# A pre-norm transformer layer on one core: stacks turned by float32r products, a new order of the first loads, four buffers of rounded FFN tiles, and the last rests and the last sum on VectorE

## The chip, the cores and the metric

One core of a Trainium2 chip runs the whole program. The metric is the device time of one execution in microseconds, and the time of a kernel is the median over its runs.

## What is computed

```python
x = x + attn(layernorm(x), Wq, bq, Wk, bk, Wv, bv, Wo, bo)   # x: (1, 1024, 256), 16 heads of 16, rope, causal softmax
h = layernorm(x)
q8 = lambda w: w.astype(float8_e4m3fn).astype(float32)
gate, up = silu((h @ q8(gate_w)) * gate_scale), (h @ q8(up_w)) * up_scale      # 256 -> 768
x = x + ((gate * up) @ q8(down_w)) * down_scale                              # 768 -> 256
```

Everything is float32. The kernel keeps that accuracy with float32r products (a rounded float32 that TensorE takes in fewer passes): a value is cut into a rounded part ("high", h) and the rest ("low", l), and products of both parts are added.

## The kernel before

The sequence has T = 8 tiles of 128 rows in NC = 2 chunks of TC = 4 tiles. Five engines each run a list of steps, and they meet through semaphores. The lists come from `plan_steps` (line 287): each step has an engine, a cost in ns and the steps that it needs, and the class `Plan` (line 128) places them greedily; among the steps that can start within `PATIENCE` of the first, the one with the highest urgency goes first, and the table `FAVOUR` (line 29) adds a number to the urgency, eight numbers for eight parts of each kind's steps. So table and costs decide the order of every queue, and which PSUM bank a step gets. Within an engine the order is then fixed, and every step that waits holds up all behind it.

The stages, by the names of the steps:

- Weights: `turn_w` (L1156, TensorE) transposes Wq, Wk, Wv, Wo; `w_copy` (L840, ScalarE) rounds, `w_low` (L958, VectorE) makes the rest. The biases are rounded by `bias_high` and `bias_low`. While loads are under way, TensorE also runs products of zeros (L1144, table `WARM_UP`).
- Each tile t: `stats`, `mean`, `eps`, `power` (GpSimd), `xn` give the normalised tile; `turn_xn` (L1163) transposes it, `xn_copy`/`xn_low` cut it. `qk` (L1171) is the four 512-column main products of queries and keys, `qk_low` (L1176, L1180) the rests and the bias, `v` (L1186, L1188) the values. `qk_copy` (L853, ScalarE) takes them out of PSUM. `rope` (L767, L771, GpSimd; the cosine product of four tiles on VectorE, L979) and `rope_sum` (L989, VectorE) rotate; `high` (L870) and `low` (L776 on GpSimd, L993 on VectorE) cut the result into `parts`. `turn_stack` (L1197) transposes `parts` in 32 groups of four, four groups a tile, and `stack_act`/`stack_dve` (L874, L996) copy them to `q_stack` and `k_stack`, rounded.
- First pass over the scores, eight units u of (chunk, four heads): `set_mask` (L1210) puts the causal mask into PSUM, `max` (L1226) the scores on it, and `taken` (L1028, VectorE) takes row maxima from PSUM, up to 1024 columns at a time. `neg`, `shift` (L1234), `shift_copy` and a DMA `shift_in` write the negated maximum as two more rows of `q_stack`.
- Second pass: `score` (L1246), `exp` (L883, ScalarE), a causal `mask` (L799, GpSimd), `pv` (L1263), then `o_copy`, `turn_o`, `norm`.
- Projection and second norm: `turn_attn` (L1278), `attn_copy`, `attn_low`, `project` (L1285), `resid`, `stats2` to `xn2`, `turn_xn2` (L1291), `xh`/`xl`.
- Weights of the FFN are rounded to fp8 in 14 pieces: `raw` (DMA), `exponent` and `magic` (VectorE), `round` (GpSimd, L782, L784), `check` (VectorE), `rounded` (GpSimd, L789). gate 0 waits for all 14.
- FFN, six column tiles a chunk: `gate`, `up` (L1303), `tanh`, `gated`, `fuse` (L1100), `fh` (L920, ScalarE, the rounded part), `fl` (L807, GpSimd, the rest), `down` (L1314, eight 256-column products), then `scaled` (L1107, VectorE, two halves a chunk), `out` (L813, GpSimd) and `store`.

The buffers fh and fl are double; `fh` n waits for `down` n-2.

## Time and profile before

| | us |
|---|---|
| median of 3 runs | 227.06 (226.72 to 227.51) |
| the profiled execution | 227.67 |
| its span, first to last instruction | 225.9 |
| TensorE busy | 206.1 (91%) |
| VectorE busy | 178.8 (79%) |
| ScalarE busy | 142.7 (63%) |
| GpSimd busy | 122.7 (54%) |
| mean granted TensorE clock | 0.974 of full speed |

Busy time of TensorE counts a product until its result is written, so a product that stands alone counts longer than one in a row of products: 91% is no distance from the peak. The difference between execution and span is launch and end.

### The profile page before, as it was taken

Reading aid. Unit: us, or ns where it says so; the run is one execution under the profiler, and the core shown is the slowest. Engines: PE = TensorE matmul, PEld = TensorE weight load, DVE = VectorE, ACT = ScalarE, POOL = GpSimd, SP = SyncE. Lnnn points to the kernel's source line nnn. Section 1 sums busy time; section 2 is a strip of 40 time slices with the busy share of each in tenths; the row PEclk is TensorE's granted clock in tenths of the full one; section 3 lists DMA queues with packets and bytes.
Section 4 is the critical chain, followed back from the end, with each engine's and each line's share of the span. In section 5 each row is a group of like instructions: output and inputs, shape, how many; then the busy total and the mean of one; then the engine's idle time right before and its main releaser. Section 6 shows DMA issues by size and latency. Waiting matters only on the chain.

```text
span 225.9 us, 4561 instructions
## 1 busy us (share of the span) xinstructions
PE 206.1 (91%) x1584; PEld 128.3 (57%) x1584; DVE 178.8 (79%) x311; ACT 142.7 (63%) x233; POOL 122.7 (54%) x147
## 2 busy tenths in 40 slices
PE   7799999999889988999889999899999999999970
PEld 2488778767535534544334444453353589888960
DVE  6869994799996999999998998899364189846711
ACT  2746779654544686676775678688899653554420
POOL 3159978901112479787185106646758335266654
PEclk9999999999967999999999999999999999999995
DMA  5910000000200000111101100011020000001002
GB/s 191 270 16 4 0 1 3 0 0 5 73 0 4 3 3 1 39 38 36 39 0 38 38 0 6 5 44 42 8 51 1 0 3 0 0 0 61 34 0 93
DMA packets 9825, 6.51 MB, mean 29 GB/s; under 512 B 4231, under 2 KB 9741, under 8 KB 9805
## 3 DMA queue, kind: packets, MB, share of 16 engines
q1 hardware_dynamic: 8048, 5.58, 8.9%
q10 hardware_dynamic: 1756, 0.66, 1.1%
q8 instruction: 13, 0.21, 0.4%
q14 instruction: 8, 0.06, 0.1%
HBM read 5.06 MB, written 1.05 MB: 27 GB/s over the span
## 4 chain that ended last, share of the span: by engine, by line
PE 47%; DVE 29%; POOL 8%; issue 7%; DMA 3%; ACT 3%; ACTq 1%; POOLq 1%; DVEq 0%
DVE maxes L1028 21%; PE ps L1263 10%; PE ps L1303 10%; PE ps L1246 7%; POOL qk_sin L771 5%; PE ps L1226 4%; PE ps L1314 3%; PE ps L1285 3%; DMA w_in<-in_L_attn_Wv_dram 3%; PE ps L1171 2%; PE ps L1197 2%; PE ps L1234 2%; DVE w_work L1003 1%; DVE w_work L1009 1%; ACT probs L883 1%
## 5 line engine op out<-in xcount | busy, mean ns | idle before, releaser
L883 ACT ACTIVATE probs<-ps 128x1024 f32<-128x1024 f32 (+3 forms) x96 | 74.4, 814 | 26.2 <-PE ps L1246 22.6
L1028 DVE TENSOR_REDUCE maxes<-ps 128x2 f32<-128x1024 f32 (+2 forms) x80 | 85.4, 1111 | 5.5 <-PE ps L1226 5.1
L1263 PE MATMUL ps<-probs,v_ones 128*32 128x512 f32 (+3 forms) x384 | 42.0, 514 | 0.1
L1246 PE MATMUL ps<-q_stack,k_stack 50*128 50x512 f32 (+3 forms) x192 | 38.3, 403 | 4.0 <-DVE maxes L1028 2.6
L1226 PE MATMUL ps<-k_stack,q_stack 48*128 48x512 f32 (+3 forms) x192 | 37.8, 411 | 1.6 <-DVE maxes L1028 0.7
L799 POOL TENSOR_SCALAR_AFFINE_SELECT probs<-probs 128x512 f32<-128x512 f32 x32 | 20.5, 642 | 30.6 <-ACT probs L883 30.3
L1246 PEld LDWEIGHTS ps<-q_stack,k_stack 50*128 50x128 f32 x192 | 19.0, 185 | 27.5 <-ACT probs L883 15.4
L1226 PEld LDWEIGHTS ps<-k_stack,q_stack 48*128 48x128 f32 x192 | 18.5, 190 | 12.1 <-ACT probs L883 4.5
L807 POOL TENSOR_TENSOR fl<-fuse,fh 128x512 fp32r<-128x512 f32 x12 | 15.4, 1287 | 14.4 <-ACT fh L920 14.4
L1197 PE MATMUL ps<-ident_sb,parts 128*128 128x128 f32 x128 | 19.5, 278 | 0.1
L771 POOL TENSOR_TENSOR qk_sin<-w_work,sin_sb 128x256 f32<-128x256 f32 x16 | 17.5, 1121 | 3.6 <-ACT w_work L853 3.6
L782 POOL TENSOR_TENSOR w_work<-w_work 128x384 f32<-128x384 f32 (+1 forms) x14 | 12.5, 891 | 9.8 <-DVE w_work L1009 9.8
L1210 PE MATMUL ps<-mask_bf,ident_bf 64*128 64x128 bf16 (+1 forms) x192 | 15.8, 240 | 2.1 <-DVE maxes L1028 1.8
L1197 PEld LDWEIGHTS ps<-ident_sb,parts 128*128 128x128 f32 x128 | 14.6, 141 | 3.5 <-issue 1.1
L1263 PEld LDWEIGHTS ps<-probs,v_ones 128*32 128x32 f32 x384 | 7.9, 109 | 11.5 <-issue 7.2
L914 ACT ACTIVATE tanh_sb<-ps,half_gate 128x512 f32<-128x512 f32 x12 | 8.3, 691 | 9.2 <-PE ps L1303 8.7
L1210 PEld LDWEIGHTS ps<-mask_bf,ident_bf 64*128 64x128 bf16 x192 | 6.2, 94 | 13.4 <-DVE maxes L1028 6.2
L784 POOL TENSOR_TENSOR w_work<-w_work 128x384 f32<-128x384 f32 (+1 forms) x14 | 12.6, 901 | 1.1
L1314 PE MATMUL ps<-w_down,fh 128*128 128x256 f32 x48 | 12.2, 288 | 1.0 <-POOL fl L807 1.0
L920 ACT CAST fh<-fuse 128x512 fp32r<-128x512 f32 x12 | 7.5, 624 | 7.6 <-PE ps L1314 5.5
L874 ACT CAST k_stack<-ps 128x512 fp32r<-128x512 f32 x16 | 9.3, 586 | 4.5 <-PE ps L1197 4.3
L1314 PE MATMUL ps<-w_down,fl 128*128 128x256 f32 x48 | 11.9, 281 | 0.0
(109 smaller groups left out, 377.9 us busy)
## 6 DMA issues: line engine op xcount, KB each, us to landing
out_dram<-out_sb SPq DMA_DIRECT2D x4, 256.0 KB, 2.1
w_work<-in_L_ffn_gate_w_dram SPq DMA_DIRECT2D x4, 192.0 KB, 2.3
w_work<-in_L_ffn_up_w_dram SPq DMA_DIRECT2D x4, 192.0 KB, 2.3
w_work<-in_L_ffn_down_w_dram SPq DMA_DIRECT2D x6, 128.0 KB, 2.0
x_sb<-in_L_attn_x_dram SPq DMA_DIRECT2D x1, 512.0 KB, 5.8
x_sb<-in_L_attn_x_dram SPq DMA_DIRECT2D x2, 128.0 KB, 3.3
w_in<-in_L_attn_Wk_dram ACTq DMA_DIRECT2D x1, 256.0 KB, 4.2
w_in<-in_L_attn_Wq_dram SPq DMA_DIRECT2D x1, 256.0 KB, 3.9
```

Of the source, the lines that this page charges most:

```text
L771: last = nc.gpsimd.tensor_tensor(o[:, :, :, a], v[:, :, :, 1 - a], s[:, :, a].unsqueeze(1).to_broadcast([P, 2 * H, D // 2]), ALU.mult)
L799: nc.gpsimd.affine_select(out=block_, in_=block_, compare_op=ALU.is_ge, fill=0.0, base=0, pattern=[[0, G], [1, P]], channel_multiplier=-1) ...
L807: nc.gpsimd.tensor_tensor(fl[:, n % 2, :], fuse[:, n % 2, :], fh[:, n % 2, :].bitcast(fp32), ALU.subtract).then_inc(fl_ready, 1)
L883: nc.scalar.activation(probs[:, k % PROBS, 2 * pair:2 * pair + 2, q0:C], ps[:, b0:b1 + 1:b1 - b0, q0:C], ACT.Exp, scale=SCALE).then_inc(ex ...
L1028: nc.vector.reduce_max(maxes[:, u % 2, k0 // C, col:col + 2 * ni].rearrange("p (i b) -> p b i", b=2), ps[:, bank:bank + 2, 0:ni * w].rearr ...
L1197: last = nc.tensor.transpose(ps[:, bank[0], h * P:(h + 1) * P], parts[:, t % 2, b // 2, 2 * i:2 * i + 2, :].rearrange("p h r -> p (h r)"). ...
L1210: nc.tensor.matmul(ps[:, o, 0:ni * w].rearrange("p (i w) -> p i w", i=ni)[:, :, w - P:w], ident_bf[mine, s, :], mask_bf[mine, s, :].unsque ...
L1226: last = nc.tensor.matmul(ps[:, bank[a], i * w:(i + 1) * w], half(q_stack, g, h, STACK)[:, t * P:(t + 1) * P], half(k_stack, g, h, STACK)[ ...
L1246: last = nc.tensor.matmul(ps[:, bank[i], q0:C], half(k_stack, g, h, ROWS)[:, j * P:(j + 1) * P], half(q_stack, g, h, ROWS)[:, c * C + q0:( ...
L1263: last = nc.tensor.matmul(ps[32 * h:32 * h + 32, o, q0:C], v_ones[:, j, (g * G + h) * (D + 1):(g * G + h) * (D + 1) + 32], probs[:, k % PR ...
L1303: last = nc.tensor.matmul(ps[:, bank[0], :], w[:, k, it * P:(it + 1) * P], xs[:, k, :], start=(k == 0 and a == 0), stop=(k == EK - 1 and a ...
L1314: last = nc.tensor.matmul(ps[:, o[i // 2], (i % 2) * E:(i % 2 + 1) * E], fs[:, n % 2, i * P:(i + 1) * P], w_down[:, it, :], start=(it == 0 ...
```

## The change

- `turn_stack`: the four transpositions of a group become ordinary products of `parts` (as float32r, a value that is already rounded) with `ident_r`, an identity rounded to float32r. ScalarE makes `ident_r`, and the two bf16 identities, inside `mask_copy` and no longer at its start; the first group waits for it.
- First loads: Wv moves from ScalarE's queue to SyncE's, ahead of the last x load; the rope tables of chunk 0 move from ScalarE's queue to SyncE's, behind the mask; each bias is loaded by one DMA for both rows; `down_bc` is loaded before the last weight piece, with waits of its own, and lies in memory used earlier by others. The preset of `v_ones` writes only the columns that nothing else writes.
- `fh` and `fl` have F_AHEAD = 4 buffers; `fh` n waits for `down` n-4. `fl` 10 and 11 and the last `out` run on VectorE. `down` counts in two halves, so that `scaled` of the first half waits for its own half only. `fl_of` and `fl_done` (new) give the operands of a rest and the semaphore and count that tell it is made, GpSimd's or VectorE's.
- `PATIENCE`, all of `FAVOUR` and some costs are others, so every queue has another order.

```diff
 PATIENCE = {
-    'gpsimd': 1500, 'scalar': 200, 'stay': 500, 'sync': 400, 'tensor': 100, 'vector': 100,
+    'gpsimd': 100, 'scalar': 50, 'stay': 500, 'sync': 50, 'tensor': 100, 'vector': 100,
 }
 FAVOUR = {
...
-    'turn_stack': (-1921, -5000, -1000, -40000, 3000, 300, -80000, -20000),
+    'turn_stack': (1000, -3000, 0, 40000, 1000, 300, -300, 49500),
...
-WARM_UP = {("turn_w", 0): 8, ("turn_w", 1): 1, ("turn_xn", 1): 5, ("qk", 0): 2}
+OUT_BY_DVE = [3]
+FL_BY_DVE = [10, 11]
+F_AHEAD = 4
+
+WARM_UP = {("turn_w", 0): 8, ("turn_w", 1): 2, ("turn_xn", 1): 4, ("qk", 0): 2}
...
-            p.add(("turn_stack", n), "tensor", 437.0, [("low_dve" if t in LOW_BY_DVE else "low", t), at("turn_stack", n - 1)], banks=1)
+            p.add(("turn_stack", n), "tensor", 250.0, [("low_dve" if t in LOW_BY_DVE else "low", t), at("turn_stack", n - 1), ("mask_copy", 0)], banks=1)
...
-    p.add(("mask_copy", 0), "scalar", 300.0, [("mask_in", 0)])
+    p.add(("mask_copy", 0), "scalar", 1250.0, [("mask_in", 0)])
...
-        p.add(("fuse", n), "vector", 665.0, [("up", n), ("gated", n), at("fl", n - 2)], frees=("up", n))
-        p.add(("fh", n), "scalar", 522.0, [("fuse", n), at("down", n - 2)])
-        p.add(("fl", n), "gpsimd", 1235.0, [("fh", n)])
-        p.add(("down", n), "tensor", 953.0, [("fl", n), at("scaled", 2 * c - 1) if it == 0 else None],
+        p.add(("fuse", n), "vector", 665.0, [("up", n), ("gated", n), at("fl_dve" if n - 2 in FL_BY_DVE else "fl", n - 2)], frees=("up", n))
+        p.add(("fh", n), "scalar", 522.0, [("fuse", n), at("down", n - F_AHEAD)])
+        fl = ("fl_dve" if n in FL_BY_DVE else "fl", n)
+        p.add(fl, "vector" if n in FL_BY_DVE else "gpsimd", 600.0 if n in FL_BY_DVE else 1235.0, [("fh", n)])
+        p.add(("down", n), "tensor", 953.0, [fl, at("scaled", 2 * c - 1) if it == 0 else None],
...
-            p.add(("out", k), "gpsimd", 1225.0, [("scaled", k), at("store", k - 2)])
-            p.add(("store", k), "sync", 372.0, [("out", k)], late=1900.0)
+            if k in OUT_BY_DVE:
+                p.add(("out_dve", k), "vector", 605.0, [("scaled", k), at("store", k - 2)])
+            else:
+                p.add(("out", k), "gpsimd", 1225.0, [("scaled", k), at("store", k - 2)])
+            p.add(("store", k), "sync", 372.0, [("out_dve" if k in OUT_BY_DVE else "out", k)], late=1900.0)
...
+        ident_r = sb("ident_r", [P, P], fp32r)
...
-        down_bc = sb("down_bc", [P, E])
...
-        fh = sb("fh", [P, 2, C], fp32r)
-        fl = sb("fl", [P, 2, C], fp32r)
+        fh = sb("fh", [P, F_AHEAD, C], fp32r)
+        fl = sb("fl", [P, F_AHEAD, C], fp32r)
+        down_bc = sb("down_bc", [P, E])
...
+            load_w(2)
             load_x(3)
 
             sp.dma_start(causal_sb[:, 0, :], causal[:, C - P:C]).then_inc(mask_in, 16)
             for b in range(2):
                 sp.dma_start(causal_sb[HALF * b:HALF * (b + 1), 1, :],
                              causal[HALF * (1 - b):HALF * (2 - b), C - P:C]).then_inc(mask_in, 16)
-            for table, sb_table in ((cos_t, cos_sb), (sin_t, sin_sb)):
-                load_rope(sp, table, sb_table, 1)
+            for c in range(NC):
+                for table, sb_table in ((cos_t, cos_sb), (sin_t, sin_sb)):
+                    load_rope(sp, table, sb_table, c)
             load_w(3)
             sp.dma_start(bo_bc[:, :], bo.rearrange("(a n) -> a n", a=1).to_broadcast([P, E])).then_inc(bo_in, 16)
...
                         sp.wait_ge(rope_cos_done, len(COS_BY_DVE))
+                    if n == len(weight_pieces) - 1:
+
+                        sp.wait_ge(stack_turned, 4 * T)
+                        sp.wait_ge(v_done, T)
+                        sp.dma_start(down_bc[:, :], down_scale.rearrange("(a n) -> a n", a=1).to_broadcast([P, E])).then_inc(down_in, 16)
                     if n >= 2:
...
             act.dma_start(w_in[:, 1, :, :], Wk.rearrange("(b p) e -> p b e", p=P)).then_inc(qkv_w_in[1], 16)
             for i, b in enumerate((bq, bk, bv)):
-                for r in BIAS_ROWS:
-                    act.dma_start(bias_raw[r:r + 1, i * E:(i + 1) * E], b.rearrange("(a n) -> a n", a=1)).then_inc(bias_in, 16)
-            act.dma_start(w_in[:, 2, :, :], Wv.rearrange("(b p) e -> p b e", p=P)).then_inc(qkv_w_in[2], 16)
+                act.dma_start(bias_raw[BIAS_ROWS[0]:BIAS_ROWS[1] + 1:BIAS_ROWS[1] - BIAS_ROWS[0], i * E:(i + 1) * E],
+                              b.rearrange("(a n) -> a n", a=1).to_broadcast([2, E])).then_inc(bias_in, 16)
             act.wait_ge(warm_set, 1)
             nc.scalar.activation(exp_of_zero[:, :], warm[0:1, 0:1], ACT.Exp)
-            for table, sb_table in ((cos_t, cos_sb), (sin_t, sin_sb)):
-                load_rope(act, table, sb_table, 0)
-            act.wait_ge(ident_in, 16)
-            nc.scalar.copy(ident_bf[:, 0, :], ident_sb[:, :])
-            for b in range(2):
-                last = nc.scalar.copy(ident_bf[:, 1, HALF * b:HALF * (b + 1)], ident_sb[:, HALF * (1 - b):HALF * (2 - b)])
-            last.then_inc(ident_ready, 1)
             for step in order["scalar"]:
                 kind, n = step[:2]
                 if kind == "mask_copy":
+                    act.wait_ge(ident_in, 16)
+                    nc.scalar.copy(ident_r[:, :], ident_sb[:, :])
+                    nc.scalar.copy(ident_bf[:, 0, :], ident_sb[:, :])
+                    for b in range(2):
+                        last = nc.scalar.copy(ident_bf[:, 1, HALF * b:HALF * (b + 1)], ident_sb[:, HALF * (1 - b):HALF * (2 - b)])
+                    last.then_inc(ident_ready, 1)
                     act.wait_ge(mask_in, 48)
                     nc.scalar.copy(mask_bf[:, :, :], causal_sb).then_inc(mask_set, 1)
                 elif kind == "w_copy":
                     act.wait_ge(w_turned, n + 1)
                     nc.scalar.copy(weights_of(n, 0), turned_weights(n)).then_inc(w_copied, 1)
                 elif kind == "bias_high":
-                    act.wait_ge(bias_in, 96)
+                    act.wait_ge(bias_in, 48)
                     act.wait_ge(ones_set, 1)
                     for r, dst in zip(BIAS_ROWS, (bias_rows, bias_cut)):
                         last = nc.scalar.copy(dst[r:r + 1, :], bias_raw[r:r + 1, :])
...
                                          scale=half_gate[:, it:it + 1]).then_inc(tanh_done, 1)
                 elif kind == "fh":
                     act.wait_ge(fuse_done, n + 1)
-                    if n >= 2:
-                        act.wait_ge(down_done, n - 1)
-                    nc.scalar.copy(fh[:, n % 2, :], fuse[:, n % 2, :]).then_inc(fh_ready, 1)
+                    if n >= F_AHEAD:
+                        act.wait_ge(down_done, 2 * (n - F_AHEAD + 1))
+                    nc.scalar.copy(fh[:, n % F_AHEAD, :], fuse[:, n % 2, :]).then_inc(fh_ready, 1)
 
         @block.vector
         def _(dve):
...
             nc.vector.memset(bias_rows[:, :].bitcast(fp32), 0.0).then_inc(ones_set, 1)
-            nc.vector.memset(v_ones[:, :, :], 1.0).then_inc(v_pads_set, 1)
+            nc.vector.memset(v_ones[:, :, 0:H * (D + 1)].rearrange("p t (h r) -> p t h r", r=D + 1)[:, :, :, D:D + 1], 1.0)
+            nc.vector.memset(v_ones[:, :, H * (D + 1):], 1.0).then_inc(v_pads_set, 1)
             for step in order["vector"]:
                 kind, n = step[:2]
...
                     if n >= 2:
-                        dve.wait_ge(fl_ready, n - 1)
+                        dve.wait_ge(*fl_done(n - 2))
                     nc.vector.scalar_tensor_tensor(fuse[:, n % 2, :], gated[:, n % 2, :], half_gu[:, it:it + 1],
                                                    ps[:, banks_of["up", n][0], :], ALU.mult, ALU.mult).then_inc(fuse_done, 1)
                 elif kind == "scaled":
                     c, b = divmod(n, 2)
-                    dve.wait_ge(down_done, FK * (c + 1))
+                    if n == 0:
+                        dve.wait_ge(down_in, 16)
+
+                    dve.wait_ge(down_done, 2 * FK * (c + 1) - 1 + b)
                     if n >= 2:
                         dve.wait_ge(out_ready, n - 1)
                     nc.vector.tensor_tensor(scaled[:, b, :, :],
                                             ps[:, banks_of["down", FK * c][b], :].rearrange("p (t e) -> p t e", t=2),
                                             down_bc[:, :].unsqueeze(1).to_broadcast([P, 2, E]), ALU.mult).then_inc(scaled_done, 1)
+                elif kind == "fl_dve":
+                    dve.wait_ge(fh_ready, n + 1)
+                    nc.vector.tensor_tensor(*fl_of(n)).then_inc(fl_ready_dve, 1)
+                elif kind == "out_dve":
+                    dve.wait_ge(scaled_done, n + 1)
+                    if n >= 2:
+                        dve.wait_ge(stored[n - 2], 16)
+                    nc.vector.tensor_tensor(out_sb[:, n % 2, :, :], scaled[:, n % 2, :, :],
+                                            x_sb[:, 2 * n:2 * n + 2, :], ALU.add).then_inc(out_ready_dve, 1)
...
                         pe.wait_ge(pads_set, 1)
+                        pe.wait_ge(ident_ready, 1)
                     pe.wait_ge(*low_done(t))
                     for h in range(4):
                         i = 4 * (b % 2) + h
-                        last = nc.tensor.transpose(ps[:, bank[0], h * P:(h + 1) * P],
-                                                   parts[:, t % 2, b // 2, 2 * i:2 * i + 2, :].rearrange("p h r -> p (h r)").bitcast(fp32), ident_sb[:, :])
+
+                        last = nc.tensor.matmul(ps[:, bank[0], h * P:(h + 1) * P],
+                                                parts[:, t % 2, b // 2, 2 * i:2 * i + 2, :].rearrange("p h r -> p (h r)"),
+                                                ident_r[:, :], start=True, stop=True)
                     last.then_inc(stack_turned, 1)
                 elif kind == "set_mask":
                     u, m = step[1:]
...
                     c, it = divmod(n, FK)
                     o = banks_of["down", FK * c]
                     pe.wait_ge(fh_ready, n + 1)
-                    pe.wait_ge(fl_ready, n + 1)
+                    pe.wait_ge(*fl_done(n))
                     for i in range(TC):
                         for a, fs in enumerate((fh, fl)):
 
                             last = nc.tensor.matmul(ps[:, o[i // 2], (i % 2) * E:(i % 2 + 1) * E],
-                                                    fs[:, n % 2, i * P:(i + 1) * P], w_down[:, it, :],
+                                                    fs[:, n % F_AHEAD, i * P:(i + 1) * P], w_down[:, it, :],
                                                     start=(it == 0 and a == 0 and i % 2 == 0),
                                                     stop=(it == FK - 1 and a == 1), skip_group_check=True)
-                    last.then_inc(down_done, 1)
+                        if i % 2 == 1:
+                            last.then_inc(down_done, 1)
 
 
 # ---- launch: one core; inputs and outputs as the reference has them ----
```

Where the first maximum stands on TensorE, before (L1197 turns a group, L1186 and L1188 are values, L1210 sets the mask, L1226 are the scores):

```order
L1186 MATMUL ps<-w_t,xn_t 128x256 x6
L1188 MATMUL ps<-bias_rows,ones 128x256
L1197 MATMUL ps<-ident_sb,parts 128x128 x4
L1186 MATMUL ps<-w_t,xn_t 128x256 x6
L1188 MATMUL ps<-bias_rows,ones 128x256
L1197 MATMUL ps<-ident_sb,parts 128x128 x4
L1210 MATMUL ps<-mask_bf,ident_bf 128x256 x4
L1226 MATMUL ps<-k_stack,q_stack 128x128 x4
L1210 MATMUL ps<-mask_bf,ident_bf 128x2x128 x4
```

and in the changed kernel (L1238 turns, L1225 and L1227 are values, L1202 transposes a normalised tile, L1252 sets the mask, L1268 are the scores, L1210 are now the main products of queries and keys):

```order
L1225 MATMUL ps<-w_t,xn_t 128x256 x6
L1227 MATMUL ps<-bias_rows,ones 128x256
L1238 MATMUL ps<-ident_r,parts 128x128 x4
L1202 MATMUL ps<-ident_sb,w_work 128x128 x2
L1238 MATMUL ps<-ident_r,parts 128x128 x4
L1252 MATMUL ps<-mask_bf,ident_bf 128x256 x4
L1268 MATMUL ps<-k_stack,q_stack 128x128 x4
L1252 MATMUL ps<-mask_bf,ident_bf 128x2x128 x4
L1268 MATMUL ps<-k_stack,q_stack 128x256 x4
L1252 MATMUL ps<-mask_bf,ident_bf 128x128 x4
L1268 MATMUL ps<-k_stack,q_stack 128x384 x2
```

Before, all eight tiles are projected and 16 groups turned ahead of the first mask. Now six tiles are projected and twelve groups turned, and the projections of tiles 6 and 7 follow between later maxima.

The same place on VectorE, before (L993 and L962 make rests, L989 is a rope sum, L979 a cosine product, L1028 takes maxima):

```order
L993 TENSOR_TENSOR parts<-qk_rot,parts 128x2x16x16
L962 TENSOR_TENSOR xn_t<-ps,xn_t 128x256
L989 TENSOR_TENSOR qk_rot<-qk_cos,qk_sin 128x512
L979 TENSOR_TENSOR qk_cos<-w_work,cos_sb 128x512
L989 TENSOR_TENSOR qk_rot<-qk_cos,qk_sin 128x512
L1028 TENSOR_REDUCE maxes<-ps 128x2x2 x2
L1028 TENSOR_REDUCE maxes<-ps 128x2 x4
```

and now (L1020 and L989 make rests, L1016 is a rope sum, L1006 a cosine product, L981 normalises, L1055 takes maxima):

```order
L1023 CAST q_stack<-ps 128x4x128
L1016 TENSOR_TENSOR qk_rot<-qk_cos,qk_sin 128x512
L989 TENSOR_TENSOR xn_t<-ps,xn_t 128x256
L1055 TENSOR_REDUCE maxes<-ps 128x2x2 x2
L1055 TENSOR_REDUCE maxes<-ps 128x2 x2
L981 TENSOR_SCALAR w_work<-x_sb,mean_var,rstd 128x256
L1016 TENSOR_TENSOR qk_rot<-qk_cos,qk_sin 128x512
L1006 TENSOR_TENSOR qk_cos<-w_work,cos_sb 128x512
L1055 TENSOR_REDUCE maxes<-ps 128x2 x2
L1055 TENSOR_REDUCE maxes<-ps 128x2x2
L989 TENSOR_TENSOR xn_t<-ps,xn_t 128x256
L1016 TENSOR_TENSOR qk_rot<-qk_cos,qk_sin 128x512
```

Four maxima now stand ahead of the rope sums of tiles 5 and 6.

The end of VectorE's queue, before:

```order
L1090 SCALAR_TENSOR_TENSOR gated<-tanh_sb,ps 128x512
L1100 SCALAR_TENSOR_TENSOR fuse<-gated,half_gu,ps 128x512
L1090 SCALAR_TENSOR_TENSOR gated<-tanh_sb,ps 128x512
L1100 SCALAR_TENSOR_TENSOR fuse<-gated,half_gu,ps 128x512 x2
L1107 TENSOR_TENSOR scaled<-ps,down_bc 128x512 x2
```

and now:

```order
L1127 SCALAR_TENSOR_TENSOR fuse<-gated,half_gu,ps 128x512 x2
L1142 TENSOR_TENSOR fl<-fuse,fh 128x512
L1117 SCALAR_TENSOR_TENSOR gated<-tanh_sb,ps 128x512
L1127 SCALAR_TENSOR_TENSOR fuse<-gated,half_gu,ps 128x512
L1142 TENSOR_TENSOR fl<-fuse,fh 128x512
L1137 TENSOR_TENSOR scaled<-ps,down_bc 128x512 x2
L1147 TENSOR_TENSOR out_sb<-scaled,x_sb 128x512
```

The last two rests (L1142) and the last sum (L1147) are new on VectorE; GpSimd has nine and then one sum less.

## Rows read from the trace of the kernel before

**Rows 1.** The page, part 1: busy us, share of the span, instructions.

```profile
PE 206.1 (91%) x1584; PEld 128.3 (57%) x1584; DVE 178.8 (79%) x311; ACT 142.7 (63%) x233; POOL 122.7 (54%) x147
```

**Rows 2.** Windows: from:to, us; busy PE, PEld, DVE, ACT, POOL; granted clock, DMA, GB/s.

```profile
10.20:42.70 32.50, 31.48 (x216) 26.98 (x218) 25.43 (x52) 23.37 (x49) 26.38 (x26) 1.00 0.07 15
42.70:64.00 21.30, 19.20 (x202) 12.95 (x200) 21.23 (x28) 11.90 (x20) 4.71 (x5) 1.00 0.06 21
71.00:157.10 86.10, 80.91 (x701) 39.22 (x699) 80.14 (x121) 62.21 (x90) 49.34 (x62) 1.00 0.07 21
157.10:178.90 21.80, 21.07 (x177) 8.97 (x177) 10.66 (x31) 19.46 (x30) 14.80 (x22) 1.00 0.08 20
178.90:220.00 41.10, 39.67 (x236) 34.35 (x236) 26.59 (x57) 18.54 (x33) 20.32 (x18) 1.00 0.04 14
```

**Rows 3.** Timeline of VectorE: start, length, what, idle before it.

```profile
41.08 1.66 DVE L989 TENSOR_TENSOR qk_rot<-qk_cos,qk_sin 128x512 f32<-128x512 f32 x1 [2.93 <-POOL parts L776]
...
42.66 9.26 DVE L1028 TENSOR_REDUCE maxes<-ps 128x4 f32<-128x512 f32 x10
```

**Rows 4.** Chain of waits, timeline and DMA issues (KB, us to landing), to 14 us.

```profile
3.83 6.21 DMA w_in<-in_L_attn_Wv_dram
...
1.71 1.49 SPq L683 DMA_DIRECT2D x_sb<-in_L_attn_x_dram  x3
...
10.89 2.18 PE L1171 MATMUL ps<-w_t,xn_t 128*128 128x512 f32 x8
13.78 1.27 ACT L853 COPY w_work<-ps 128x512 f32<-128x512 f32 x2 [1.92 <-PE ps L1180]
...
x_sb<-in_L_attn_x_dram SPq DMA_DIRECT2D x1, 512.0 KB, 5.8
```

**Rows 5.** Chain of waits between 31 and 36 us: start, us, what.

```profile
32.36 0.44 PE ps L1197 x4
...
32.80 0.72 PE ps L1186 x6
...
34.73 0.93 PE ps L1171 x4
```

**Rows 6.** Groups by line: weight loads of a transposition and of float32r products.

```profile
L1197 PEld LDWEIGHTS ps<-ident_sb,parts 128*128 128x128 f32 x128 | 14.6, 141 | 3.5 <-issue 1.1 <-ACT k_stack L874 0.5 <-ACT v_ones L857 0.3
...
L1226 PEld LDWEIGHTS ps<-k_stack,q_stack 48*128 48x128 f32 x192 | 18.5, 190 | 12.1 <-ACT probs L883 4.5 <-DVE maxes L1028 3.3 <-issue 2.9
```

**Rows 7.** Timeline of TensorE in the FFN.

```profile
198.63 0.47 PE L1303 MATMUL ps<-xh,w_gate 128*128 128x512 f32 x1 [0.42 <-DVE xl L1082]
```

**Rows 8.** Timeline of the end, and one group by line: rests on VectorE.

```profile
215.53 0.28 PE L1314 MATMUL ps<-w_down,fh 128*128 128x256 f32 x1
...
217.42 1.27 POOL L807 TENSOR_TENSOR fl<-fuse,fh 128x512 fp32r<-128x512 f32 x1 [0.59 <-ACT fh L920]
...
220.06 1.29 DVE L1107 TENSOR_TENSOR scaled<-ps,down_bc 128x512 f32<-128x512 f32 x2 [3.58 <-PE ps L1314]
220.83 2.48 POOL L813 TENSOR_TENSOR out_sb<-scaled,x_sb 128x512 f32<-128x512 f32 x2 [2.14 <-DVE scaled L1107]
222.12 1.59 SPq L733 DMA_DIRECT2D out_dram<-out_sb  x2
...
L993 DVE TENSOR_TENSOR parts<-qk_rot,parts 128x512 fp32r<-128x512 f32 x4 | 2.9, 736 | 0.6 <-ACT parts L870 0.6
```

**Rows 9.** Windows around the low clock.

```profile
57.00:64.00 7.00, 5.48 (x61) 3.43 (x60) 7.00 (x9) 4.29 (x6) 0.64 (x1) 1.00 0.18 59
64.00:71.00 7.00, 6.77 (x35) 2.55 (x36) 6.12 (x9) 1.84 (x4) 1.90 (x2) 0.51 0.01 2
71.00:72.40 1.40, 1.40 (x12) 0.99 (x11) 0.00 (x0) 1.27 (x3) 0.00 (x0) 1.00 0.00 0
```

**Rows 10.** The last rounded weight piece and the thirteenth score of the last unit.

```profile
174.49 0.72 POOL L789 TENSOR_TENSOR w_down<-w_work 128x256 fp32r<-128x256 f32 x1
...
174.84 0.19 PEld L1246 LDWEIGHTS ps<-q_stack,k_stack 50*128 50x128 f32 x2 [0.17 <-issue]
```

172 lines of the change are left out of this document (91 added, 81 removed), and 14 rows, old and new, of the table FAVOUR.

## The prediction

> **What bounds the kernel now.** Read the stages first, then who waits in each. Over the whole span TensorE is busy 91% and VectorE 79% [rows 1], which names no bound; the table by stage does [rows 2]. From 10.2 to 42.7 us (projection, rope, turning) TensorE has work nearly all the time (31.5 of 32.5 us) while VectorE has 25.4. From 42.7 VectorE, taking maxima, is full: 21.2 of 21.3 us, then 80.1 of 86.1 up to 157.1. From 157.1 to 178.9 ScalarE has the most work that cannot overlap (19.5 of 21.8 us, the exponentials), and from 178.9 to 220 the FFN keeps TensorE at 39.7 of 41.1. So VectorE's 7.1 idle us before its first maximum are lost: what follows is its own queue, already full. The timeline of VectorE shows the largest piece: its sum for rope tile 6 waited 2.93 us for GpSimd's subtraction (L776), and behind it the first maximum began at 42.66 [rows 3].
>
> **Part 1, the start.** The first four 512-column products of the projection began at 10.89, because TensorE's queue had the turning of Wv in front, and Wv, issued at 3.83, took 6.21 us [rows 4]. Wv is now SyncE's fifth load. SyncE's three x loads are issued from 1.71 in 1.49 us, and the last of them, in whose place Wv stands, took 5.8 us [rows 4]: issued at 2.7, Wv lands by about 8.5, 1.5 us earlier. It is turned in 0.44, and tile 0 can start at 9.0. x for tiles 4 to 7 moves one issue back and is wanted only after 12 us. Then the order helps: main products, rests and bias of tile 0 now stand together, where two tiles' main products stood together before their rests; that is one group of four less in front, 0.93 us [rows 5]. Against this, ScalarE now rounds the biases ahead of the first weight copy, and the identity and mask between Wv's copy and tile 0's, and waits there for the mask: its last load is the fourth issue behind Wv's, so at 4.7 by 0.5 each, and with the same 5.8 lands at 10.5. The first chunk's rope tables move from ScalarE's queue to SyncE's, behind the mask: the sine table, two issues later, lands near 11.5, early enough for a copy that ends at 12.3. I take ScalarE's copy of tile 0 from 13.78 to 11.7 and TensorE 2.0 us earlier. The halved number of bias loads and the shorter preset of v_ones lie beside waits for x: nothing, and if x came sooner nothing still.
>
> **Part 2, maxima between the projections.** The new order puts the first mask and maximum behind the twelfth turned group instead of the sixteenth and in front of two tiles' projections. Per tile that moves 0.93 (main), 0.46+0.23 (rests and bias, as half and a fourth of 0.93), 0.72+0.12 (v) behind it; with four turned groups of 0.44 and one x transposition (0.22, two of the same products) this is 2 x 2.46 + 1.76 + 0.22 = 6.9 us of TensorE [rows 5]. The first maximum comes at about 42.7 - 6.9 - 2.0 = 33.8. Of VectorE's work, two rope sums, one cosine product, one normalisation and one rest then stand behind it, some 2.9 us, so its queue is ahead by 42.7 - 33.8 - 2.9 = 6.0 us. That is not all kept: the stretch 42.7 to 64 held 19.2 us of TensorE in 21.3 [rows 2]; 6.9 more in 21.3+2.9 overruns by 1.9, and mixing the shapes costs switches. **Gain 4.0** (between 0, if TensorE takes it all back, and 6.0). Other queues passed: on GpSimd rope tile 7 goes behind the subtractions of tiles 5 and 6, which VectorE waited for, and is itself needed only in the second chunk; SyncE loads down_bc late, behind products that are then long finished, and nothing waits for it before 200 us: nothing for both, and if that cover failed, one load of 5 us.
>
> **Part 3, the stacks.** 128 transpositions of float32 become float32r products, each with its own weight load. Now four take 0.44 us, 0.110 each. No row has 128 float32r columns against a fresh load on all rows. Bound from below: 512 columns take 0.93/4 = 0.232, 256 take 0.72/6 = 0.120, hence 0.056 for each 128 columns and 0.064 for 128. From above: 0.120, as for 256. I take 0.113, near the upper end, since a float32r load is recorded with 190 ns against 141 for a transposition's [rows 6] and four loads in a row cannot hide under products half as long. That is 128 x 0.003 = **0.4 us slower**, of which I count 0.3. The Trainium skill (TensorE: Matmul & The Clock Gate, LDWEIGHTS) puts a load of 128 columns at columns over 1.2, 107 ns, whatever the product; its section Back-to-back issue gap has 81 ns for a sustained pair at 128 columns. By the first the sum stays; by the second it would lose 128 x 0.029 = 3.7 us, an estimate.
>
> **Part 4, FFN up to its end.** gate 0, up 0 and gate 1 (3 x 0.93 = 2.8 us) now stand among the last exponentials, and the projections of tiles 2 and 3 (1.4 us) stand in front of the last maxima. The stretch 157.1 to 178.9 has TensorE at 21.1 of 21.8 already, but less 1.4 plus 2.8 overruns by 0.7 only: **gain 1.5** with friction (between -1 and 2.8). The four buffers of fh end the wait of 0.42 us at 198.63, where the last transposed tiles stood behind a rounding [rows 7]: **gain 0.4**.
>
> **Part 5, the tail.** Three down groups follow the last up product from 215.53, and end at about 220.0, just ahead of scaled (220.06); back to back they need 8 x 0.12 x 3 = 2.9, so 1.6 us is waiting (for fh and GpSimd's fl of 1.27) [rows 8]. Now a fourth group covers them, all four hanging behind the last up: the path through fuse and fh took 217.42 - 215.53 = 1.9 us, VectorE's subtraction takes 0.74 [rows 8], with handing over 2.8 against the cover of 2.9. **Gain 1.6**. Then VectorE scaled two halves (1.29) and GpSimd added both (2.48), ending at 223.3. Now the first half starts four products (0.47) sooner and VectorE adds the second in about 0.7: from 220.0, scaled at 220.9, added at 221.6, but SyncE issues one store after the other (1.59 for two, so about 0.4 each of work), leaving **1.3** of 1.7.
>
> **Sum.** -4.0 + 0.3 - 1.5 - 0.4 - 1.6 - 1.3 = -8.5 us. The profiled execution took 227.67 us (span 225.9), so 219.2 there; the median shown, 227.06, lies 0.6 below, so the forecast is **218.6 us**. About 0.3% (0.7 us) is what a measurement of this kernel can tell from no change.
>
> **The rivals.**
> A. The stacks run at the lower bound. TensorE loses 128 x 0.046 = 5.9 us; TensorE limits up to the first maximum (48 products, 2.2) and in the overrun (1.9), so 4 us more come off: 214.6. For it: products, unlike these transpositions, are a single pass in the 256- and 512-column rows. Against it: the loads [rows 6].
> B. The low clock goes. From 64 to 71 us the granted clock was 0.51 (1.2 GHz, the lower level), after seven us in which TensorE was busy 5.5 of 7, waiting on VectorE; VectorE then idled 0.9 of these seven and all 1.4 until 72.4 [rows 9]. With more of TensorE's work left there it may not fall: 2.3 us less, 216.3. The skill (same page, PE-mode transpose) says transpositions do not count as busy for the clock; then products would keep it up, giving this case. The trace speaks against it as the cause: the last groups of transpositions ran after 42.7 us, at a clock of 1.00 [rows 2], and the fall came only behind them.
> C. TensorE becomes the bound in the mixed stretch and returns all of part 2's gain; its shape changes cost what VectorE saved: 222.6. For it: the overrun above. Against it: in the seven us from 57 TensorE had 5.5 [rows 9], and the groups pushed back may go there.
> D. Slower. gate 0 waits for the fourteenth rounded weight piece, and eight scores stand behind it on TensorE, then exponentials on ScalarE. GpSimd wrote the last piece from 174.49; the score in front of which gate 0 now stands ran at 174.84 [rows 10]. Both move together, and each us of lateness is paid in full. It decides from 8.5 us late; at 10 us the time is 228.6. For it: VectorE's steps of the rounding stand behind steps that wait for TensorE; against it: the present margin is about zero, not minus eight.
> E. The edit does not do what it says: no, the order of the built program has the moves.
>
> **Chances.** Forecast 0.46, A 0.13, B 0.15, C 0.17, D 0.09. Range 213.5 to 224.5: below, A with part of B; above, C with part 4 gone (224.5). Faster 0.89 (all but D and a little of C), within 0.3% 0.03 (from both), slower 0.08.
>
> **What would show it.** VectorE's first maximum at 33 to 35 us; the copy of tile 0 at 11.5 to 12.5; weight loads of the stack products at about 190 ns and four of them in 0.44 to 0.48 (A: under 0.3); TensorE idle-free from last up to last down, at most 5 us from there to the end; gate 0 not waiting for a rounded piece over 1 us (D). The prediction is wrong if the first maximum comes after 38, or if VectorE idles over 8 us between it and the last.

## The result and the profile after

The changed kernel took **225.95 us** (median of 20 runs, 222.53 to 227.63) beside 226.85 us for the kernel before (20 runs, 225.84 to 227.79). The ratio of the two is 0.9895, 95% interval 0.9868 to 0.9921; it leaves out every run that is over 1.5% above the fastest of its kernel, which are 11 of the 20 runs of the changed kernel. Ten of these eleven have a mean granted clock of 0.967 or less, so 1% is what the change gives in the runs whose clock stayed up; the two medians differ by 0.4%. Forecast were 3.7%, and 225.95 lies outside the range that was given. The profiled execution took 226.35 us, its span 224.4.

The page's first part, in the columns of [rows 1]:

```profile
PE 206.0 (92%) x1584; PEld 130.7 (58%) x1584; DVE 178.8 (80%) x315; ACT 141.6 (63%) x234; POOL 117.9 (53%) x144
```

The same stages as in [rows 2], in the same columns:

```profile
10.20:42.70 32.50, 30.29 (x217) 26.28 (x218) 28.99 (x58) 23.48 (x53) 22.81 (x23) 1.00 0.08 14
42.70:64.00 21.30, 19.23 (x201) 15.08 (x200) 19.98 (x26) 13.89 (x26) 6.92 (x8) 1.00 0.00 2
71.00:157.10 86.10, 81.91 (x682) 39.35 (x674) 78.14 (x123) 58.75 (x82) 45.65 (x57) 0.92 0.07 20
157.10:178.90 21.80, 20.44 (x162) 8.65 (x162) 12.06 (x33) 18.98 (x30) 14.36 (x21) 1.00 0.09 26
178.90:220.00 41.10, 40.36 (x258) 34.13 (x250) 28.44 (x59) 18.06 (x34) 19.29 (x19) 1.00 0.04 14
```

VectorE, which idled 7.1 us before 42.7, now has 28.99 of these 32.5 us, 3.6 more. But from 71 to 157.1 TensorE's granted clock is 0.92 where it was 1.00, and VectorE has 78.14 us of work there instead of 80.14. The last maximum ends at 159.5 instead of 157.1. Only what comes behind it is shorter: 64.9 us to the end instead of 68.8.

**The start** is the first thing that went another way. The chain of waits (start, us, what):

```profile
3.40 4.78 DMA probs<-in_L_attn_bv_dram
...
8.21 0.83 ACT bias_rows L871
...
9.05 0.84 ACT probs L871
...
9.91 0.95 DVE bias_rows L998
...
10.89 0.42 DVE w_work L981
...
11.36 0.44 PE ps L1202 x2
...
12.66 1.14 PE ps L1210 x4
```

and the waits in two of these places, from the timeline (in brackets: idle time before, and what ended it):

```profile
8.21 0.83 ACT L871 CAST bias_rows<-probs 1x768 fp32r<-1x768 f32 x1 [2.80 <-DMA probs<-in_L_attn_bv_dram]
...
11.36 0.44 PE L1202 MATMUL ps<-ident_sb,w_work 128*128 128x128 f32 x2 [3.19 <-DVE w_work L981]
```

The biases, whose loads stand behind Wk's, landed at 8.2. ScalarE rounds them ahead of the first weight copy now, so it stood still for 2.80 us and then rounded for 1.7. VectorE's queue has the rest of the biases (L998) ahead of the second normalised tile (L981), and TensorE waited 3.2 us for that tile. The first main product starts at 12.65, not 10.89 as in [rows 4], and not at 9.0.

**The maxima.** VectorE, and in the last two lines what GpSimd did meanwhile (timelines; start, us, engine, what, idle before):

```profile
36.63 3.54 DVE L1055 TENSOR_REDUCE maxes<-ps 128x4 f32<-128x512 f32 x4
...
43.66 2.95 DVE L1055 TENSOR_REDUCE maxes<-ps 128x2 f32<-128x1024 f32 x3 [1.63 <-PE ps L1268]
...
50.32 1.20 DVE L1068 TENSOR_SCALAR neg_max<-maxes 128x16 fp32r<-128x16 f32 x1
51.56 1.20 DVE L1069 SCALAR_TENSOR_TENSOR neg_max<-maxes,neg_max 128x16 fp32r<-128x16 f32 x1
...
85.05 1.23 DVE L1055 TENSOR_REDUCE maxes<-ps 128x2 f32<-128x1024 f32 x1 [2.51 <-PE ps L1268]
...
50.21 1.29 POOL L805 TENSOR_TENSOR parts<-qk_rot,parts 128x512 fp32r<-128x512 f32 x1 [4.83 <-ACT parts L896]
51.46 1.27 POOL L796 TENSOR_TENSOR qk_cos<-w_work,cos_sb 128x512 f32<-128x512 f32 x1
```

The first maximum comes at 36.63 instead of 42.66 [rows 3]. At 50.32 two instructions of 16 columns, the negation of the first unit's maxima, take 1.20 us each, as long as GpSimd's two instructions run beside them. And VectorE waits for TensorE's scores, most of all where TensorE's clock is down (2.51 us at 85.05).

From the start of the first maximum to the end of the last, before and then in a repeat of the changed kernel at a mean clock of 0.981 ("unchanged2" below; windows, columns as above):

```profile
42.66:157.09 114.43, 106.91 (x938) 54.75 (x934) 107.53 (x157) 75.99 (x113) 55.99 (x69) 0.97 0.06 20
...
37.91:157.96 120.05, 112.56 (x1002) 62.52 (x1000) 111.98 (x168) 82.91 (x126) 62.78 (x77) 0.99 0.06 19
```

VectorE's work in this stretch grew by 4.4 us and its idle time from 6.9 to 8.1 us. In the profiled run of the changed kernel (36.63 to 159.49) the work is the same, 111.95 us, and the idle time is 10.9 us.

**The clock** (windows; columns as above):

```profile
76.00:80.00 4.00, 3.14 (x22) 1.96 (x22) 4.00 (x6) 3.02 (x4) 1.09 (x2) 0.75 0.02 4
80.00:84.00 4.00, 3.56 (x20) 0.88 (x18) 2.54 (x4) 0.47 (x1) 0.64 (x1) 0.50 0.00 0
...
88.00:92.00 4.00, 3.09 (x32) 1.86 (x32) 3.86 (x5) 3.21 (x5) 2.89 (x4) 0.96 0.00 0
92.00:96.00 4.00, 4.00 (x22) 0.94 (x20) 3.93 (x7) 0.98 (x2) 1.92 (x4) 0.50 0.00 0
```

Twice TensorE was busy only 3.1 of 4 us and the clock fell to 0.50 there or right behind (1.2 GHz of 2.4); in [rows 9] it fell once. Such a stretch does not settle it: in this same run TensorE was busy 2.94 us from 58 to 62, and the clock stayed at 1.00 behind; in the run "unchanged" it was busy 3.06 us in these four, and the clock was at 0.56 from 62 to 66.

**The end:**

```profile
215.41 0.28 PE L1356 MATMUL ps<-w_down,fh 128*128 128x256 f32 x1
...
218.96 1.29 DVE L1137 TENSOR_TENSOR scaled<-ps,down_bc 128x512 f32<-128x512 f32 x2 [1.20 <-PE ps L1356]
...
219.11 0.28 PE L1356 MATMUL ps<-w_down,fl 128*128 128x256 f32 x1
...
219.73 1.26 POOL L841 TENSOR_TENSOR out_sb<-scaled,x_sb 128x512 f32<-128x512 f32 x1 [5.60 <-DVE scaled L1137]
220.28 1.26 DVE L1147 TENSOR_TENSOR out_sb<-scaled,x_sb 128x512 f32<-128x512 f32 x1
221.01 0.92 SPq L762 DMA_DIRECT2D out_dram<-out_sb  x2
```

TensorE runs without a gap from the last up product through four down groups. From the start of the last down product to the end are 5.3 us instead of 6.2.

### The profile page after: what moved, and what is told of

Same layout as the page of the kernel before. It is cut to its first block, busy times and chain, and to the rows that moved or that the text cites. A ratio compares the mean times of both kernels' runs of the same rounds, so it can differ in the third digit from the quotient of the medians.

```text
span 224.4 us, 4562 instructions
## 1 busy us (share of the span) xinstructions
PE 206.0 (92%) x1584; PEld 130.7 (58%) x1584; DVE 178.8 (80%) x315; ACT 141.6 (63%) x234; POOL 117.9 (53%) x144
## 4 chain that ended last, share of the span: by engine, by line
PE 69%; DVE 17%; issue 5%; ACT 4%; DMA 2%; ACTq 1%; DVEq 0%
PE ps L1305 14%; DVE maxes L1055 10%; PE ps L1345 10%; PE ps L1288 9%; PE ps L1268 7%; PE ps L1238 5%; PE ps L1356 5%; PE ps L1210 3%; ACT probs L909 3%; PE ps L1252 3%; PE ps L1327 3%; PE ps L1225 2%; DMA probs<-in_L_attn_bv_dram 2%; PE ps L1311 2%; PE ps L1215 2%
## 5 line engine op out<-in xcount | busy, mean ns | idle before, releaser
L1055 DVE TENSOR_REDUCE maxes<-ps 128x2 f32<-128x1024 f32 (+2 forms) x80 | 85.3, 1108 | 9.1 <-PE ps L1268 8.7
L1305 PE MATMUL ps<-probs,v_ones 128*32 128x512 f32 (+3 forms) x384 | 43.3, 531 | 0.4 <-ACT probs L909 0.4
L828 POOL TENSOR_SCALAR_AFFINE_SELECT probs<-probs 128x512 f32<-128x512 f32 x32 | 21.1, 659 | 35.4 <-ACT probs L909 35.4
L1268 PE MATMUL ps<-k_stack,q_stack 48*128 48x512 f32 (+3 forms) x192 | 37.6, 419 | 1.2 <-DVE maxes L1055 0.9
L1288 PEld LDWEIGHTS ps<-q_stack,k_stack 50*128 50x128 f32 x192 | 19.8, 192 | 30.2 <-ACT probs L909 15.4
L1268 PEld LDWEIGHTS ps<-k_stack,q_stack 48*128 48x128 f32 x192 | 18.6, 195 | 9.9 <-DVE maxes L1055 4.3
L1238 PE MATMUL ps<-ident_r,parts 128*128 128x128 f32 x128 | 19.2, 275 | 1.0 <-DVE parts L1020 0.9
L1238 PEld LDWEIGHTS ps<-ident_r,parts 128*128 128x128 f32 x128 | 17.2, 191 | 4.1 <-issue 2.5
L836 POOL TENSOR_TENSOR fl<-fuse,fh 128x512 fp32r<-128x512 f32 x10 | 13.0, 1305 | 12.4 <-ACT fh L946 12.4
L1252 PE MATMUL ps<-mask_bf,ident_bf 64*128 64x128 bf16 (+1 forms) x192 | 16.1, 245 | 2.1 <-ACT probs L909 1.3
L800 POOL TENSOR_TENSOR qk_sin<-w_work,sin_sb 128x256 f32<-128x256 f32 x16 | 16.2, 1035 | 2.1 <-ACT w_work L879 2.1
L1117 DVE SCALAR_TENSOR_TENSOR gated<-tanh_sb,ps 128x512 f32<-128x512 f32 x12 | 8.2, 686 | 10.2 <-ACT tanh_sb L940 10.2
L1252 PEld LDWEIGHTS ps<-mask_bf,ident_bf 64*128 64x128 bf16 x192 | 6.1, 97 | 9.7 <-ACT probs L909 3.6
```

The costliest lines, as they stand in the source:

```text
L800: last = nc.gpsimd.tensor_tensor(o[:, :, :, a], v[:, :, :, 1 - a], s[:, :, a].unsqueeze(1).to_broadcast([P, 2 * H, D // 2]), ALU.mult)
L828: nc.gpsimd.affine_select(out=block_, in_=block_, compare_op=ALU.is_ge, fill=0.0, base=0, pattern=[[0, G], [1, P]], channel_multiplier=-1) ...
L836: nc.gpsimd.tensor_tensor(*fl_of(n)).then_inc(fl_ready, 1)
L1055: nc.vector.reduce_max(maxes[:, u % 2, k0 // C, col:col + 2 * ni].rearrange("p (i b) -> p b i", b=2), ps[:, bank:bank + 2, 0:ni * w].rearr ...
L1238: last = nc.tensor.matmul(ps[:, bank[0], h * P:(h + 1) * P], parts[:, t % 2, b // 2, 2 * i:2 * i + 2, :].rearrange("p h r -> p (h r)"), id ...
L1252: nc.tensor.matmul(ps[:, o, 0:ni * w].rearrange("p (i w) -> p i w", i=ni)[:, :, w - P:w], ident_bf[mine, s, :], mask_bf[mine, s, :].unsque ...
```

## Experiments

Each was timed beside the kernel before; where two edits are compared, it is by kernels that were timed together or by runs of the same granted clock. Timed together were unchanged, bias_late, transposed and tail_gpsimd; bias_first, filled and old_order; neg_early and both; three, two_buffers and unchanged2. Kernels with intervals that overlap are not told apart by their ratios. The table gives the median and lowest time, the ratio to the kernel before with its interval, and from each profile the clock, the start of the first main product and of the first maximum, the end of the last maximum, and the span.

| kernel | median, lowest us | ratio | clock | product | first max | last max | span |
|---|---|---|---|---|---|---|---|
| before | 226.85, 225.84 | 1 | 0.974 | 10.89 | 42.66 | 157.09 | 225.9 |
| changed | 225.95, 222.53 | 0.9895 (0.9868 to 0.9921) | 0.963 | 12.65 | 36.63 | 159.49 | 224.4 |
| unchanged | 225.06, 223.55 | 0.9921 (0.9884 to 0.9958) | 0.965 | 12.42 | 37.25 | 160.13 | 225.1 |
| unchanged2 | 225.33, 222.88 | 0.9909 (0.9875 to 0.9943) | 0.981 | 12.69 | 37.91 | 157.96 | 222.9 |
| bias_late | 223.85, 221.76 | 0.9858 (0.9799 to 0.9917) | 0.963 | 9.43 | 35.15 | 157.95 | 222.8 |
| bias_first | 226.96, 224.80 | 0.9981 (0.9949 to 1.0014) | 0.973 | 13.59 | 37.41 | 157.99 | 222.8 |
| transposed | 224.90, 224.08 | 0.9933 (0.9898 to 0.9969) | 0.981 | 12.53 | 37.74 | 157.79 | 222.7 |
| tail_gpsimd | 226.42, 225.33 | 0.9983 (0.9951 to 1.0015) | 0.978 | 12.32 | 37.53 | 157.51 | 223.6 |
| filled | 226.00, 224.25 | 0.9954 (0.9917 to 0.9991) | 0.979 | 12.23 | 37.26 | 157.31 | 222.2 |
| old_order | 224.08, 223.56 | 0.9872 (0.9832 to 0.9912) | 0.985 | 9.94 | 41.71 | 154.87 | 222.0 |
| neg_early | 222.66, 222.11 | 0.9834 (0.9784 to 0.9884) | 0.987 | 12.80 | 36.77 | 155.34 | 220.2 |
| both | 223.33, 220.94 | 0.9803 (0.9751 to 0.9855) | 0.972 | 8.87 | 34.71 | 156.40 | 221.3 |
| three | 222.44, 219.79 | 0.9773 (0.9713 to 0.9833) | 0.974 | 9.35 | 34.83 | 155.30 | 220.2 |
| two_buffers | 231.22, 230.80 | 1.0196 (1.0155 to 1.0236) | 0.974 | 12.68 | 37.67 | 157.61 | 229.0 |

**unchanged, unchanged2.** No edit.

> The changed kernel once more, nothing edited. In its profile TensorE's clock is down twice (near 78 to 85 us and 91 to 98 us), where the kernel before has one such stretch (64 to 71). Theory 1 (each stretch at half clock costs about 2 us, and their number differs from run to run): times fall in groups, near 222.6 us with a mean granted clock of 0.987, near 224.7 with 0.980 and near 226.5 with 0.965. Theory 2 (the number of stretches is fixed by the program's order): every run has two, and this profile shows the falls at the same places within 1 us.

> The changed kernel again, unedited, on the chip of these runs. Expected: 224.5 to 226.0 us as the median, 222.6 in a run whose granted clock is 0.987, and three quarters of the runs under 0.985.

Theory 1. The first profile has the clock down near 62 to 69 us and 83 to 87, the second near 81 to 85; in the changed kernel's own it was 78 to 85 and 92 to 99. Both repeats also have a fall at the start that the first profile has not, right behind TensorE's wait for the biases. Windows of unchanged2:

```profile
10.00:12.00 2.00, 0.59 (x5) 0.60 (x6) 1.97 (x4) 1.42 (x4) 0.00 (x0) 1.00 0.80 195
12.00:16.00 4.00, 4.00 (x13) 2.85 (x12) 3.85 (x13) 2.03 (x8) 1.11 (x2) 0.61 0.15 1
```

Seven of the nine profiles in which TensorE waits about 3 us there (in bias_first for Wk, else for the biases) have that fall (not the changed kernel's own, not neg_early), and none of the five without the wait: before, old_order, bias_late, both, three. Over the 44 runs of this kernel the time goes with the mean granted clock: 20 runs at 0.956 to 0.967 have a median of 226.75 us, 8 at 0.972 to 0.974 have 225.2, 13 at 0.980 or 0.981 have 224.62, and three at 0.987 or 0.988 have 222.5 to 222.9. The kernel before, in the 81 runs timed beside the experiments, has 227.6 at 0.974 or 0.975 (24 runs), 227.2 at 0.980 or 0.981 (10), and four runs above 0.99 at 225.0 to 225.2. So at a like clock the change is worth 2.4 to 2.6 us. The mean clock over all runs is 0.972 for the changed kernel and 0.976 for the one before (without one run of 246.05 us at a clock of 0.752): more falls take a part of it back.

**bias_late.**

```diff
+    put_behind("scalar", ("bias_high", 0), ("w_copy", 1))
+    put_behind("vector", ("bias_low", 0), ("w_low", 1))
```

> ScalarE rounds the biases behind the second weight copy, not ahead of the first, and VectorE makes their rest behind the rests of Wk; nothing else is moved. Theory 1 (the start was lost because ScalarE waited 2.80 us for the biases and then rounded them for 1.7 with the weights behind): the first main product of the projection starts at 9.5 to 10 us instead of 12.65, ScalarE's copy of tile 0 at about 11.8 instead of 14.52, the first maximum at 33.8 to 34.5 instead of 36.63, and the time falls by about 2.5 us. Theory 2 (the rest of the kernel is bound by TensorE, not by VectorE's queue): the first maximum moves as above, but the time falls by under 1 us.

TensorE's timeline at the start:

```profile
9.43 1.16 PE L1217 MATMUL ps<-w_t,xn_t 128*128 128x512 f32 x4
...
11.42 0.73 PE L1222 MATMUL ps<-w_t,xn_t 128*128 128x512 f32 x2 [0.83 <-DVE xn_t L996]
```

The product came at 9.43 as expected, and then the rests waited 0.83 us, since bias_low still stood ahead of the first tile's rest on VectorE. Of the 3.2 us, the first maximum got 1.5 to 2.8 (35.15, against 36.63, 37.25 and 37.91; the last two with the early fall of the clock), and the median fell by 1.2 us against "unchanged", timed together with it. That lies between the two theories: the start was lost as theory 1 says, but about half of a gain there is used up before it reaches the end.

**bias_first.** The bias loads stand ahead of Wk's on ScalarE's queue.

```diff
             act.dma_start(ident_sb[:, :], ident).then_inc(ident_in, 16)
-            act.dma_start(w_in[:, 1, :, :], Wk.rearrange("(b p) e -> p b e", p=P)).then_inc(qkv_w_in[1], 16)
...
+            act.dma_start(w_in[:, 1, :, :], Wk.rearrange("(b p) e -> p b e", p=P)).then_inc(qkv_w_in[1], 16)
             act.wait_ge(warm_set, 1)
```

> The changed kernel with ScalarE's queue issuing the three bias loads ahead of Wk's instead of behind it; all orders as in the changed kernel. Theory 1 (the biases came late because 256 KB of Wk stood in front of them, and they held ScalarE for 2.80 us): they land by 5.5 us, the first main product starts at 9.2 to 9.8 us instead of 12.65, TensorE does not wait for the biases' rest (0.83 us did it in the kernel with the biases rounded later), the first maximum comes at 33.5 to 34.5 and the time falls by 2.0 to 3.0 us against the changed kernel. Theory 2 (a small load takes about 4.8 us wherever it stands): they land at 7 or later and under 1 us is gained.

ScalarE, TensorE, and the issue of Wk (last column: us to landing):

```profile
6.38 0.83 ACT L871 CAST bias_rows<-probs 1x768 fp32r<-1x768 f32 x1 [1.05 <-DMA probs<-in_L_attn_bv_dram]
...
9.99 1.12 PE L1195 MATMUL ps<-ident_sb,w_in 128*128 128x128 f32 x4 [3.39 <-DMA w_in<-in_L_attn_Wk_dram]
...
w_in<-in_L_attn_Wk_dram ACTq DMA_DIRECT2D x1, 256.0 KB, 6.5
```

A miss of both theories. The biases landed at 6.4, 3.5 us after the issue of the last of them, so a small load isn't bound to 4.8 us; but Wk, issued at 3.39 instead of 1.25 and thereby behind Wv's load and the last x load on SyncE's queue, took 6.5 us instead of 3.8, and TensorE waited 3.39 us for it. So the biases came 1.8 us sooner with Wk's load behind them, and moving them forward made something larger late.

**transposed.** The stacks turned as before the change.

```diff
-                        last = nc.tensor.matmul(ps[:, bank[0], h * P:(h + 1) * P],
-                                                parts[:, t % 2, b // 2, 2 * i:2 * i + 2, :].rearrange("p h r -> p (h r)"),
-                                                ident_r[:, :], start=True, stop=True)
+                        last = nc.tensor.transpose(ps[:, bank[0], h * P:(h + 1) * P],
+                                                   parts[:, t % 2, b // 2, 2 * i:2 * i + 2, :].rearrange("p h r -> p (h r)").bitcast(fp32), ident_sb[:, :])
```

> The stacks are turned by float32 transpositions with the unrounded identity again, everything else and the order as in the changed kernel. Theory 1 (a group of four costs 0.44 us as a transposition and 0.40 as products, of which 12 groups stand ahead of the first maximum): the first maximum 0.5 us later, the time 0.5 to 1.3 us longer. Theory 2 (products cost as much as they save, as forecast): within 0.3 us of the changed kernel.

The chain of waits in the changed kernel, a group of four and the four 512-column products behind it:

```profile
31.16 0.40 PE ps L1238 x4
31.56 0.98 PE ps L1210 x4
```

and with transpositions:

```profile
32.27 0.44 PE ps L1238 x4
32.71 0.93 PE ps L1210 x4
```

Theory 2. The group is 0.04 us shorter as products, and what stands behind it 0.05 longer: 1.38 and 1.37 us for both. Groups with other products behind them do the same (0.40 + 0.77 with six value products, against 0.44 + 0.72). The times agree as well, 224.90 and 225.06.

**tail_gpsimd.**

```diff
+    for n in globals()["FL_BY_DVE"]:
+        order["vector"].remove(("fl_dve", n))
+        order["gpsimd"].insert(order["gpsimd"].index(("fl", n - 1)) + 1, ("fl", n))
+    for k in globals()["OUT_BY_DVE"]:
+        order["vector"].remove(("out_dve", k))
+        order["gpsimd"].insert(order["gpsimd"].index(("out", k - 1)) + 1, ("out", k))
+    FL_BY_DVE, OUT_BY_DVE = [], []
...
-                    dve.wait_ge(down_done, 2 * FK * (c + 1) - 1 + b)
+                    dve.wait_ge(down_done, 2 * FK * (c + 1))
```

> The last two rests and the last sum run on GpSimd again and both halves of the last sum's input wait for all products; the order of all else, with four down groups behind the last up, stays. Theory 1 (the fourth group covers the rests whichever engine makes them, and only the sum and the halves pay): from the first product of the last up to the end 10.0 to 10.5 us instead of 9.2, so 0.8 to 1.3 us slower. Theory 2 (VectorE's rests are what closed the gap): over 10.6 us, as before the change, and TensorE idles over 1 us between last up and last down.

Theory 1: GpSimd adds both halves again, as in [rows 8],

```profile
218.52 2.48 POOL L849 TENSOR_TENSOR out_sb<-scaled,x_sb 128x512 f32<-128x512 f32 x2 [2.14 <-DVE scaled L1145]
```

and from the start of the last up product (213.17) to the end are 10.4 us, against 9.2. The median is 1.4 us above "unchanged". What is left of the tail's gain is then due to the fourth down group, that is, the order; no run shows that alone.

**filled.** Seven steps of the first pass are written twice.

```diff
+FILLED = [('max', 4, 4), ('max', 4, 6), ('max', 4, 7), ('max', 4, 11), ('max', 5, 0), ('max', 5, 1), ('max', 5, 4)]
...
-                    for i in range(ni):
+                    for i in range(ni * (2 if step in FILLED else 1)):
+                        i %= ni
```

> The changed kernel with seven steps of the first pass (units 4 and 5, at about 73 to 93 us) written twice by TensorE, the second writing the same values over the first: 14 more products of 512 columns, 0.43 us a step, 3.0 us of TensorE's work in the stretch where it waits for VectorE and the clock falls. Theory 1 (the clock falls behind stretches in which TensorE was busy some 3.1 of 4 us, and stays up if it has more to do): few runs or none have a granted clock under 0.98, and the median falls by 1.5 to 3 us, to 222.5 to 224. Theory 2 (the added work only takes TensorE's time): the clocks spread as before and the time grows by 0.5 to 3 us.

Neither. No run of 12 had a clock under 0.971 (20 of 44 of the changed kernel had 0.967 or less); but at a clock of 0.978 to 0.983 the runs took 224.3 to 226.4 us, against 223.6 to 225.7 without it, and the median did not fall. The edit did not fill what it was meant to: in its profile TensorE is busy 3.05 of the 4 us from 76 to 80, and the clock is down right behind, 0.59 from 80 to 84. So it is no test of theory 1.

**old_order.** The changed kernel with the tables, costs and orders of the kernel before; the two rests and the last sum are moved to VectorE, as here:

```diff
+    for n in FL_BY_DVE:
+        order["gpsimd"].remove(("fl", n))
+        order["vector"].insert(order["vector"].index(("fuse", n)) + 1, ("fl_dve", n))
```

> The changed kernel with the order tables, costs and so all queues of the kernel before; kept are the products for the stacks, the loads, four buffers, and the last two rests and the last sum on VectorE. Theory 1 (the new order gave nothing up to the last maximum, about 2.5 us behind it, and cost the start 1.8 us): first main product at about 9.8, first maximum at 40.5 to 41.5 instead of 42.66, time 223.5 to 225.0, no slower than the changed kernel. Theory 2 (the order is what gains): time 226 or more, as before the change less the tail's 1.2.

Theory 1. With the old order the other parts of the change give 3 us, as much as the whole change or more (the intervals overlap). Its last maximum ends at 154.9, 2.6 to 3.1 us before those of the new order at nearly the same clock (157.5 to 158.0), although its first comes 4 us later. Between the two it needs 113.2 us, the new order 120.1 (unchanged2), and VectorE waits 3.5 us for TensorE in its maxima there instead of 6.5. Behind the last maximum it needs 67.1 us, the new order 64.9. So the new order wins 2.2 us behind the last maximum and loses more ahead of it.

**neg_early.**

```diff
+    put_behind("vector", ("neg", 0), ("taken", 1, 1))
```

> The changed kernel with one step moved on VectorE: the negation of the first unit's maxima (two instructions of 16 columns, L1068 and L1069) stands two maxima earlier, at about 48.5 us, where GpSimd is idle. In the changed kernel it stands at 50.32, while GpSimd makes a rest and a cosine product, and takes 1.20 + 1.20 us; the same two take 0.16 + 0.18 where GpSimd is idle. Theory 1 (VectorE's instruction is held until GpSimd's has ended, and VectorE's queue sets the end): 0.16 + 0.18 us, and the last maximum and the end come 1.5 to 2.1 us earlier, 223.3 to 224.2 as the median. Theory 2 (another instruction of VectorE is held there instead, or TensorE sets the pace in this stretch): under 0.7 us is gained.

VectorE's timeline, where L1074 and L1075 are the negation and L1061 takes maxima:

```profile
48.74 0.17 DVE L1074 TENSOR_SCALAR neg_max<-maxes 128x16 fp32r<-128x16 f32 x1
48.94 0.18 DVE L1075 SCALAR_TENSOR_TENSOR neg_max<-maxes,neg_max 128x16 fp32r<-128x16 f32 x1
49.03 1.81 DVE L1061 TENSOR_REDUCE maxes<-ps 128x2 f32<-128x768 f32 x2
51.57 8.22 DVE L1061 TENSOR_REDUCE maxes<-ps 128x2 f32<-128x1024 f32 x8 [0.72 <-PE ps L1274]
```

The two instructions take 0.17 and 0.18 us. Of the 2.0 us, 0.72 became a wait for TensorE, and the maximum that stood at 52.68 is at 51.57. The median is 222.66, the best of any order so far; part of that is luck with the clock, since three of six runs had 0.987 or more. At equal clock the gain is smaller: 222.1 to 222.3 against 222.5 to 222.9 at 0.987, 223.01 against 223.6 to 225.7 at 0.980. The last maximum, too, comes 2.6 us sooner than in unchanged2, but 1.1 of these are there at the first already: its clock did not fall at the start. Theory 1 for the cause of the long instructions; at the end 0.5 to 1.6 us of the 2.0 arrive at an equal clock.

**both, three.** The moves of bias_late (with bias_low behind xn_low 0) and of neg_early; and with one more:

```diff
+    put_behind("scalar", ("bias_high", 0), ("w_copy", 1))
+    put_behind("vector", ("bias_low", 0), ("xn_low", 0))
+    put_behind("vector", ("neg", 0), ("taken", 1, 1))
+    put_behind("vector", ("neg", 4), ("taken", 5, 4))
```

> The same move together with the biases rounded behind the second weight copy, their rest behind the first tile's. Theory 1 (both losses are on VectorE's path and add up): first main product at 9.4 us, first maximum at 34.6 to 35.2, 3.0 to 4.0 us less than the changed kernel, 221.5 to 222.8 as the median, faster than either kernel. Theory 2 (once VectorE is ahead, TensorE takes the time back): under 1 us less than the kernel with the later biases alone, 223 to 223.9.

> The kernel with both moves (biases later, first negation earlier) and one more on VectorE: the joint maxima and the negation of unit 4 (max_all and neg_max, three instructions of 16 columns) stand ahead of the rounding steps behind which GpSimd starts its next piece. There max_all took 0.98 us and the second neg_max 0.86, beside 0.17 each where GpSimd is idle. Theory 1 (held by GpSimd, and VectorE's queue sets the end): 0.17 + 0.17 + 0.18 us, 1.0 to 1.5 us less than with both moves, the best runs at 219.5 to 220.2. Theory 2 (this stretch has slack, since the clock falls beside it and TensorE sets the pace): under 0.5 us less.

VectorE in "both", the joint maxima of unit 4 and their negation (L1071, L1076, L1077):

```profile
93.76 0.98 DVE L1071 TENSOR_TENSOR max_all<-maxes 128x16 f32<-128x16 f32 x1
94.77 0.17 DVE L1076 TENSOR_SCALAR neg_max<-max_all 128x16 fp32r<-128x16 f32 x1
94.98 0.86 DVE L1077 SCALAR_TENSOR_TENSOR neg_max<-max_all,neg_max 128x16 fp32r<-128x16 f32 x1
```

and in "three" (L1072, L1077, L1078):

```profile
92.76 0.17 DVE L1072 TENSOR_TENSOR max_all<-maxes 128x16 f32<-128x16 f32 x1
92.96 0.17 DVE L1077 TENSOR_SCALAR neg_max<-max_all 128x16 fp32r<-128x16 f32 x1
93.17 0.17 DVE L1078 SCALAR_TENSOR_TENSOR neg_max<-max_all,neg_max 128x16 fp32r<-128x16 f32 x1
```

The held instructions are short once GpSimd is idle beside them, again. "both" took 223.33 us (one of its six runs took 598.17, the others 220.94 to 223.53), which lies in the range of theory 2; at a clock of 0.972 or 0.973 its runs are 221.5 to 223.5, those of bias_late 223.5 to 224.6, so about 1 us comes from the earlier negation. Whether the two gains add up in full these few runs do not tell. "three" took 222.44. The best runs of the two, at clocks of 0.989 and 0.990, took 220.94 and 219.79. "three" is the fastest kernel here: 0.9773 of the kernel before, and 2.9 us under the changed kernel timed together with it (225.33). Its interval overlaps that of "both", so what the last move gives by itself is settled only by the rows and by the two best runs (1.15 us).

**two_buffers.**

```diff
+    F_AHEAD = 2
```

after the plan is made, so the order stays.

> The changed kernel and its order with two buffers of rounded tiles instead of four, so that the rounding of tile n waits for down n-2. Theory 1 (four buffers matter now because four down groups stand behind the last up, more than the 0.42 us of the wait before the change): TensorE idles 0.5 to 1.0 us between the last up and the last down, and the time is 0.5 to 1.5 us longer than the changed kernel. Theory 2 (only the one wait of 0.4 us): 0 to 0.5 us longer.

Both theories fell short: 231.22 us, 5.9 more than the changed kernel. ScalarE's timeline:

```profile
195.56 0.62 ACT L947 CAST fh<-fuse 128x512 fp32r<-128x512 f32 x1 [4.47 <-PE ps L1357]
```

fh waited 4.47 us there for a down group, which in the new order stands far behind. From the last maximum to the end are 71.4 us, not 64.9; that holds a fall of the clock from 200 to 203 us, behind four us in which TensorE was busy 2.04.

## Why the prediction missed

- **Direction and parts.** Faster was right, by 2.4 to 2.6 us at a like clock, not 8.5. In unchanged2 (span 222.9) the last maximum comes 0.9 us later than before and the rest is 3.9 us shorter.
- **Part 1 failed.** It named the rounding of the biases ahead of the first weight copy and gave it no price. It priced Wv and the mask, and not when the biases land, which ScalarE's queue now needs first. Wv came even sooner than forecast (issued at 2.69, 5.0 us, so at 7.7 instead of 8.5), and nothing came of it. The copy of tile 0 came at 14.52, not 11.7, later than before. The first maximum came at 36.6 to 37.9, not 33.8, and bias_late, both and three, with the biases out of the way, have it at 34.7 to 35.2.
- **Part 2's gain of 4.0 did not arrive.** From the start of the products to the first maximum the order did what was worked out (24.0 us in the changed kernel, 24.8 forecast; 24.8 and 25.2 in its repeats, whose clock fell there). But the first maximum 6 us earlier (4.8 in unchanged2) did not bring the last one forward. Two steps failed.
  - That instructions of VectorE are held by GpSimd was not in the sum: GpSimd's rest of tile 6 and rope of tile 7, passed as free, now run beside VectorE's negations, 2.40 us instead of 0.35, and further places beside masks and roundings cost up to 0.8 each, where the kernel before has one of 0.5.
  - What TensorE takes back was priced at 2.0 us, for the stretch up to 64 us alone, while VectorE goes on waiting for its scores up to the last maximum: 6.5 us in unchanged2 and 8.7 in the profiled run, against 5.1 before and 3.5 with the old order.
  - Of the 5.6 us by which the way from first to last maximum grew in unchanged2, 2.9 were the moved work that was foreseen, 1.5 are further busy time and 1.2 idle time. The prediction's own sign of being wrong, VectorE idle over 8 us between the first maximum and the last, is there: 10.9 us in the profiled run, 8.1 in unchanged2. How the loss divides between the two is not settled: neg_early gave back 0.5 to 1.6 of the 2.0 us that it freed.
- **The clock.** Rival B had the low clock go. It fell more often: 20 of 44 runs at 0.967 or less, 3 of 81 before. The falls that were looked at come behind stretches in which TensorE waits for VectorE, but not each such stretch brings one. By the Trainium skill (TensorE: Matmul & The Clock Gate, PE-mode transpose) transpositions do not count as busy for the clock as products do. No gain from that showed: with transpositions the mean clock over 12 runs was 0.975, with products 0.972 over 44.
- **Part 3** had +0.3 and measured zero; four loads with their products took 0.40 us, plus 0.05 in what follows, so 112 ns each against 113 forecast. The loads are recorded with 191 ns, as forecast, and 0.40 for four is far from the 0.3 of rival A. The Trainium skill (TensorE: Matmul & The Clock Gate, LDWEIGHTS) has columns over 1.2, which is 107 ns for 128 columns, an estimate that this spacing comes near to.
- **Parts 4 and 5** stood in their sum: 4.8 us forecast behind the last maximum, 3.9 measured. TensorE ran without a gap from the last up to the last down, as forecast; the rests and the last sum on VectorE with the halves of the count were worth 1.2 to 1.4, the last down to the end 0.9 instead of 1.3 (5.3 us, where at most 5 was forecast). But the buffers' term was mis-sized: 0.4 was the price of one wait in the old order; the new order, which was planned for four, loses 5.9 us without them.
- **Rival C** (TensorE bounds the mixed stretch and takes all back) is in part right in its reason, and with 222.6 nearer than the forecast: VectorE waited 1.63 us for TensorE at 43.66 and more behind it. It did not have the held instructions nor the lost start. **D** did not happen: gate 0 ran at 175.93 without a wait, the last rounded piece at 173.45.

What stays open: why the clock falls in one run and not in the next of the same program, since no experiment here changed that alone; and the rest of the way to the forecast. "three", which takes back the start and four of the held instructions, has a median of 222.44, and 219.79 in its one run at a clock of 0.990, against 218.6.

## What to carry to other kernels

An instruction that is moved to the head of a queue must be priced by when its own input lands, and a load's landing by everything issued before it on all queues. Here the biases' rounding at the head of the queue held the first product back by 3.2 us (12.65 against 9.43), and their loads ahead of Wk's by another 0.9 (13.59). A cover of "the other engine is idle anyway" has to be looked at for what the other engine holds up while it runs, and a buffer's worth is that of the order around it, not of the wait seen today. When TensorE's clock falls in only some runs, compare runs of equal granted clock before crediting an edit.

## What the runs showed of the hardware

- A VectorE instruction of 16 columns (0.17 us alone) took up to 1.20 us beside a GpSimd instruction of 1.27 to 1.29 us, and ended when that one did; moved to where GpSimd was idle, it took 0.17 again. The maxima were not held: eight of 1024 columns, begun beside GpSimd's products at 52.68, took 8.06 us, 1.01 each. The Trainium skill (SBUF — State Buffer, Who interferes with whom) says that VectorE and GpSimd share a pair of ports which one of them holds for a whole instruction, and that reductions are free of it. The trace agrees on both; the maxima here also read PSUM, so it cannot tell which of the two frees them.
- TensorE's clock fell to half behind stretches with about 3.1 of 4 us busy, but not behind all of them, at places and in numbers that differ from run to run of one program. A mean clock of 0.956 to 0.967 instead of 0.980 goes with 2.1 us of 225. While it is down, VectorE waits for TensorE (2.51 us in one place).
- A 256 KB load took 3.8 us when issued at 1.25 us and 6.5 us when issued at 3.39, behind Wv's load (256 KB, at 2.69) and one of x (512 KB, at 3.20) on the other queue.
